# Halving two sums of the second FFN's input, splitting two tail weights earlier, and a first product in another order of its terms

## The chip, the cores and the metric

The kernel runs on one core of a Trainium2 chip, in one launch. The metric is device time in microseconds (us). The engines are TensorE (PE in the profile; its weight loads are PEld), VectorE (DVE), ScalarE (ACT), GpSimd (POOL) and SyncE (SP), which issues most of the transfers. Each engine works through its own list of instructions in order, and they meet only at semaphores.

## The reference, cut to what is computed

```python
def reference(x, ids, slots, ...):            # x: 8 x 128 tokens x 512, float32
    y = cond(x)                               # x @ W.T plus a gated low-rank part (8 experts, top 2)
    x = x + attn(y)                           # seven 512-wide terms in powers of a gate, plus
                                              # silu(y @ g.T) * (y @ u.T) @ d.T, hidden width 1248
    z = x @ W2.T + b + 2 * (x @ A[slot]) @ B[slot]        # cond2: the second FFN's input
    h1 = z @ w1.T + 2 * (z @ A1.T) @ B1.T                 # hidden width 1376
    h3 = z @ w3.T + 2 * (z @ A3.T) @ B3.T
    g = silu(h1) * h3
    return x + g @ w2.T + 2 * (g @ A2.T) @ B2.T
```

## The kernel before

Tokens lie along the free axis in two halves of 512 (h = 0, 1), features along the 128 partitions in chunks. Every float32 operand is split in two parts that TensorE multiplies fast: a high part, a rounded copy made by ScalarE (`copy`, L537), and a low part, the operand less its high part, made by VectorE (`lo`, L895). A product is three matmuls of 128x512: low weight by high operand, high by low, high by high (L1395 to L1397 in `product`, L1534 to L1536 in `seven`).

Both FFNs run as blocks of a 2x2 Strassen-like scheme with seven products, `p1` to `p7`, each of six matmuls (two chunks of depth, k = 0 and 1, three matmuls each). The second FFN's first block is `F2`, the next `F2 + 1`, its last `END`; after `END` comes a tail of ordinary products with three last down weights (`tail_w2(0..2)`, pieces `P_TAIL2 + j`). A block's partial sums travel: ScalarE copies p1's bank a to bank b (`copy_ab`, L673), on which `p2` (in bank a) and `p6` (in bank b) wait; it copies b to c after p6 (`copy_bc`), on which `p7` waits; it copies p5's bank e into T (`copy_e`), on which the next block's p5 waits; VectorE adds (`add_b`, L1098) ahead of `p3`, and `add_d` (L1102, after p7) ahead of `p4`.

The operands of F2 are made of the quadrants of the second FFN's input z: B11, B21 are its first half of tokens (depth chunks 0, 1 and 2, 3), B12, B22 the second half. `base2_out(h, c)` (L842) is ScalarE's copy, with bias, of chunk c from its bank, and counts `hi_base`. From them VectorE makes T1 = B11 - B12, T2 (L1045, into T[6:8]), T3 (L1041) and T4 (L1045); `t_hi` and `t_lo` split each for `p5`, `p6`, `p7`, `p4`, `quad_hi` and `quad_lo` split B11, B21, B22 for `p1`, `p2`, `p3`. Each of these works on both chunks of depth at once, 128x1024. TensorE waits on `t_ready` and `base_ready` by the counts in `T_READY` and `QUAD_READY`. `XS2` is the input of `base2`, two of whose chunks lie in the tile of T3.

Around END, pieces 0 to 2 of the tail get a low-rank addition on VectorE (`merge_piece`, L1270) and are then split by `tail2_hi` on ScalarE (L786) and `w_lo` on VectorE. `mul0` (L1114) and `mul1` (L1121) multiply by the silu, `tail_g_hi` and `tail_g_lo` split the result for the tail.

The start: 39 small matmuls on zeros (L1462) run while the first inputs come; the first real product then waits for x's low part (`x_ready`) and the first weight columns' low part (`first_ready`).

The order of everything is written out by hand; only the waits move it in time.

## Time and profile before

| | us |
|---|---|
| median of 3 runs | 443.14 (442.55, 443.14, 444.52) |
| the profiled execution, device time | 444.49 |
| its span | 442.6 |
| PE busy | 436.2 (99%) |
| DVE busy | 347.0 (78%) |
| ACT busy | 242.1 (55%) |
| mean granted TensorE clock | 0.996 |

All times below are counted from the start of the span. 1.9 us of the profiled execution's own time lie outside its span. A matmul of 512 columns is shown with 0.39 us since its pipeline fills and empties, but the next one starts 0.23 us after it. So a wait of TensorE is read from the distance between two starts.

### The profile page before, as it was taken

Reading aid. Unit: us, or ns where it says so; the run is one execution under the profiler, and the core shown is the slowest. Engines: PE = TensorE matmul, PEld = TensorE weight load, DVE = VectorE, ACT = ScalarE, POOL = GpSimd, SP = SyncE. Lnnn points to the kernel's source line nnn. Section 1 sums busy time; section 2 is a strip of 40 time slices with the busy share of each in tenths; the row PEclk is TensorE's granted clock in tenths of the full one; section 3 lists DMA queues with packets and bytes.
Section 4 is the critical chain, followed back from the end, with each engine's and each line's share of the span. In section 5 each row is a group of like instructions: output and inputs, shape, how many; then the busy total and the mean of one; then the engine's idle time right before and its main releaser. Section 6 shows DMA issues by size and latency. Waiting matters only on the chain.

```text
span 442.6 us, 5657 instructions
## 1 busy us (share of the span) xinstructions
PE 436.2 (99%) x1969; PEld 358.4 (81%) x1969; DVE 347.0 (78%) x518; ACT 242.1 (55%) x361; POOL 40.6 (9%) x64
## 2 busy tenths in 40 slices
PE   8999999999999999999999999999999999999987
PEld 7788888888888888888887887788888888888776
DVE  4856699667889778988799678799998799888543
ACT  6455443436666456564675558576655667654410
POOL 1003200000000100004300000010001011000000
PEclk9999999999999999999999999999999999999989
DMA  8504900045565556556450033154545444461004
GB/s 273 164 0 153 245 2 1 12 120 117 120 133 158 150 123 145 122 127 200 117 172 21 18 91 71 45 99 122 112 117 114 96 113 99 114 137 56 0 9 183
DMA packets 22172, 47.26 MB, mean 107 GB/s; under 512 B 2881, under 2 KB 4945, under 8 KB 22145
## 3 DMA queue, kind: packets, MB, share of 16 engines
q1 hardware_dynamic: 16992, 32.51, 24.4%
q0 software_dynamic: 5152, 14.39, 17.8%
q8 instruction: 16, 0.26, 0.3%
q14 instruction: 12, 0.09, 0.1%
HBM read 37.98 MB, written 2.10 MB: 91 GB/s over the span
## 4 chain that ended last, share of the span: by engine, by line
PE 87%; DVE 7%; ACT 5%; issue 1%; DVEq 0%
PE PS L1534 20%; PE PS L1535 20%; PE PS L1536 20%; PE PS L1395 8%; PE PS L1396 8%; PE PS L1397 8%; DVE HT L895 1%; ACT HT L537 1%; ACT G L537 1%; PE PS L1462 1%; DVE G L895 1%; PE PS L1650 1%; DVE X L1313 1%; ACT WU L537 1%; DVE raw L1268 1%
## 5 line engine op out<-in xcount | busy, mean ns | idle before, releaser
L1534 PE MATMUL PS<-HT,WU 128*128 128x512 f32 x294 | 115.0, 391 | 0.7 <-ACT PS L537 0.7
L1535 PE MATMUL PS<-HT,WU 128*128 128x512 f32 x294 | 114.5, 390 | 0.0
L1536 PE MATMUL PS<-HT,WU 128*128 128x512 f32 x294 | 114.4, 389 | 0.0
L537 ACT ACTIVATE WU<-raw 128x256 fp32r<-128x256 f32 (+2 forms) x60 | 56.4, 940 | 29.3 <-PE PS L1536 17.0
L895 DVE TENSOR_TENSOR WU<-raw,WU 128x256 fp32r<-128x256 f32 (+2 forms) x61 | 65.0, 1065 | 4.8 <-ACT WU L537 4.7
L537 ACT ACTIVATE PS<-PS 128x512 f32<-128x512 f32 x58 | 33.9, 584 | 61.4 <-PE PS L1536 37.8
L1534 PEld LDWEIGHTS PS<-HT,WU 128*128 128x128 f32 x294 | 55.2, 188 | 13.4 <-ACT PS L537 1.2
L1536 PEld LDWEIGHTS PS<-HT,WU 128*128 128x128 f32 x294 | 55.2, 188 | 11.7
L537 ACT ACTIVATE G<-T 128x512 fp32r<-128x512 f32 (+3 forms) x62 | 49.5, 810 | 27.0 <-DVE T L1136 14.0
L1535 PEld LDWEIGHTS PS<-HT,WU 128*128 128x128 f32 x294 | 55.2, 188 | 10.9
L895 DVE TENSOR_TENSOR G<-T,G 128x512 fp32r<-128x512 f32 (+3 forms) x59 | 53.1, 915 | 12.2 <-ACT G L537 11.6
L1534 PE MATMUL PS<-G,WU 128*128 128x512 f32 x112 | 43.6, 389 | 0.0
L1535 PE MATMUL PS<-G,WU 128*128 128x512 f32 x112 | 43.6, 389 | 0.0
L1536 PE MATMUL PS<-G,WU 128*128 128x512 f32 x112 | 43.6, 389 | 0.0
L692 ACT ACTIVATE T<-PS 128x512 f32<-128x512 f32 x42 | 24.9, 593 | 12.8 <-PE PS L1536 12.8
L1102 DVE TENSOR_TENSOR T<-PS,T 128x512 f32<-128x512 f32 x29 | 19.9, 688 | 14.6 <-PE PS L1536 14.6
L1098 DVE TENSOR_TENSOR PS<-PS,T 128x512 f32<-128x512 f32 x29 | 20.2, 696 | 11.9 <-ACT T L537 9.6
L1395 PE MATMUL PS<-G,WU 128*128 128x512 f32 x68 | 26.5, 390 | 0.0
L1397 PE MATMUL PS<-G,WU 128*128 128x512 f32 x68 | 26.5, 389 | 0.0
L1396 PE MATMUL PS<-G,WU 128*128 128x512 f32 x68 | 26.5, 389 | 0.0
L1395 PE MATMUL PS<-G 128*128 128x512 f32 (+1 forms) x63 | 24.5, 390 | 1.9 <-DVE G L895 1.9
L506 POOL DMA_DIRECT2D raw<-in_parts x14 | 12.1, 862 | 145.5 <-DMA raw<-in_parts 145.5
(163 smaller groups left out, 693.3 us busy)
## 6 DMA issues: line engine op xcount, KB each, us to landing
raw<-in_pieces SPq DMA_DIRECT2D x73, 256.0 KB, 3.0
raw<-in_parts SPq DMA_DIRECT2D x14, 512.0 KB, 3.8
raw<-delta POOLq DMA_DIRECT2D x13, 512.0 KB, 5.6
raw<-in_parts POOLq DMA_DIRECT2D x14, 384.0 KB, 5.2
X<-in_x SPq DMA_DIRECT2D x8, 256.0 KB, 5.7
raw<-in_pieces SPq DMA_DIRECT2D x14, 128.0 KB, 2.5
out_x<-X SPq DMA_DIRECT2D x7, 256.0 KB, 2.0
su_raw<-in_stk_up POOLq DMA_DIRECT2D x6, 192.0 KB, 5.7
```

The lines of the kernel that those rows point to most:

```text
L506: pool.dma_start(raw_flat[:, at:at + 768], parts[q][:, 1024:1792], accum_op=ALU.add).then_inc(sum_two[k], 16)
L537: return nc.scalar.activation(o, i, ACT.Copy)
L692: nc.scalar.activation(T[:, h, :], bank, ACT.Silu).then_inc(silu[h], 1)
L895: return V.tensor_tensor(dst, full, f32(hi), ALU.subtract)
L1098: V.tensor_tensor(bank_b(q), bank_b(q), T[:, 4, :], ALU.add).then_inc(added_b, 1)
L1102: V.tensor_tensor(T[:, 5, :], bank_c(q), T[:, 4, :], ALU.add).then_inc(added_d, 1)
L1395: pe.matmul(o, w[:, 1, cols], xx[:, 0, :], start=start, stop=False)
L1396: pe.matmul(o, w[:, 0, cols], xx[:, 1, :], start=False, stop=False)
L1397: return pe.matmul(o, w[:, 0, cols], xx[:, 0, :], start=False, stop=stop)
L1534: pe.matmul(bank, w[:, 1, cols], hi, start=start and kc == 0, stop=False, skip_group_check=not start)
L1535: pe.matmul(bank, w[:, 0, cols], low, start=False, stop=False, skip_group_check=not start)
L1536: mm = pe.matmul(bank, w[:, 0, cols], hi, start=False, stop=kc == 1, skip_group_check=not start)
```

## The change

Four edits.

1. At F2, T2, T3 and the split of B22 are made per chunk of depth (k = 0, then k = 1), each step 128x512. Chunk 0 is worked on between `base2_out(1, 2)` and `base2_out(1, 3)` on ScalarE. T4 stays whole and is split ahead of `copy_e(F2)` on ScalarE and of `add_b(F2)` on VectorE. The inputs of base2 that lay in T3's tile move to T4's.
2. On TensorE, `p2(F2 + 1)` no longer stands between `p5(F2)` and `p6(F2)`; `p5(F2 + 1)` stands between `p6(F2)` and `p7(F2)` instead, and `p2(F2 + 1)` goes back into its own block.
3. In the block END, the splits of tail weights 0 and 1 and the addition of piece 2 come ahead of `copy_e(END)` and `add_b(END)`; before, they stood behind the block. Weight 2 is still split behind it.
4. The very first product is issued as high by high, high by low, low by high, each with its own wait.

No matmul is added or taken away. VectorE has six instructions more, ScalarE three, all at F2.

```diff
--- before.py
+++ after.py
@@ -230,7 +230,7 @@
         TERM = [[G[:, 2 * m + h] for m in range(ORDERS + 1)] for h in range(HALVES)]
         H = [[HT[:, (B11, B21)[c // 2], c % 2] for c in range(KC)], [HT[:, (B12, B22)[c // 2], c % 2] for c in range(KC)]]
 
-        XS2 = [[HT[:, T1 + k // 2, k % 2] for k in range(KC)], [HT[:, T3, 0], HT[:, T3, 1], G[:, 10], G[:, 11]]]
+        XS2 = [[HT[:, T1 + k // 2, k % 2] for k in range(KC)], [HT[:, T4, 0], HT[:, T4, 1], G[:, 10], G[:, 11]]]
         W2 = [G[:, 2 * k] for k in range(KC)]
         A2S = G[:, 8]
         B2S = DW
@@ -363,6 +363,10 @@
 
             return KC * (HALVES + h) + c + 1
 
+        def t_count(k):
+
+            return 6 + 3 * k
+
         def unit(s, c):
             return C1 * s + c
 
@@ -729,6 +733,9 @@
                 copy_bc(q)
                 if F2 < q <= END - 2:
                     delta_hi(q + 2)
+                if q == END:
+                    for j in range(2):
+                        tail2_hi(j)
                 if odd:
                     t23_hi(s, c)
                 elif up and is_up(q) and c < TAIL:
@@ -761,8 +768,7 @@
                 if q in SU_AT:
                     su_hi(SU_AT[q])
                 if q == END:
-                    for j in range(3):
-                        tail2_hi(j)
+                    tail2_hi(2)
                     for h in range(HALVES):
                         tail_g_hi(s, c + 1, h)
 
@@ -845,6 +851,14 @@
             def quad_hi(op, n):
                 act.wait_ge(hi_base, n)
                 copy(HT[:, op, :, 0, :], HFQ[1][op]).then_inc(hi_quad, 1)
+
+            def quad_half_hi(op, k, n):
+                act.wait_ge(hi_base, n)
+                copy(HT[:, op, k, 0, :], HFQ[1][op][:, k, :]).then_inc(hi_quad, 1)
+
+            def t_half_hi(op, k, src, n):
+                act.wait_ge(t_made, n)
+                copy(HT[:, op, k, 0, :], src).then_inc(hi_t, 1)
 
             low_hi(0)
             low_hi(1)
@@ -863,16 +877,20 @@
             base2_out(1, 1)
             t_hi(T1, HFQ[1][B11], 5, 5)
             delta_hi(F2 + 2)
-            base2_out(1, 2)
-            base2_out(1, 3)
-
-            copy_ab(F2)
-            t_hi(T2, T[:, 6:8, :], 6, 6)
-            copy_ab(F2 + 1)
-            t_hi(T3, HFQ[1][B12], 7, 7)
-            quad_hi(B22, base2(1, 3))
+            for k in range(2):
+                base2_out(1, 2 + k)
+                if k:
+                    copy_ab(F2)
+                else:
+                    quad_half_hi(B22, k, base2(1, 2 + k))
+                t_half_hi(T2, k, T[:, 6 + k, :], t_count(k))
+                if k:
+                    copy_ab(F2 + 1)
+                t_half_hi(T3, k, HFQ[1][B12][:, k, :], t_count(k) + 1)
+                if k:
+                    quad_half_hi(B22, k, base2(1, 2 + k))
+            t_hi(T4, HFQ[1][B21], 11, 10)
             copy_e(F2)
-            t_hi(T4, HFQ[1][B21], 8, 8)
             block_silu(F2, 0)
             copy_bc(F2)
             block_silu(F2, 1)
@@ -1182,6 +1200,10 @@
                 if q < END:
                     sums(q + 1)
                     part1_lo(q + 1)
+                else:
+                    for j in range(2):
+                        w_lo(P_TAIL2 + j, tail_w2(j))
+                    merge_piece(2)
                 if odd:
                     t23_lo(s, c)
                 elif up and is_up(q) and c < TAIL:
@@ -1221,10 +1243,8 @@
                     for j in range(2):
                         merge_piece(j)
                 if q == END:
-                    merge_piece(2)
                     mul0(s, c + 1)
-                    for j in range(3):
-                        w_lo(P_TAIL2 + j, tail_w2(j))
+                    w_lo(P_TAIL2 + 2, tail_w2(2))
                     for h in range(HALVES):
                         tail_g_lo(s, c + 1, h)
 
@@ -1347,6 +1367,14 @@
                 dve.wait_ge(hi_quad, n)
                 lo(HT[:, op, :, 1, :], q2[op], HT[:, op, :, 0, :]).then_inc(base_ready, 1)
 
+            def quad_half_lo(op, k, n):
+                dve.wait_ge(hi_quad, n)
+                lo(HT[:, op, k, 1, :], q2[op][:, k, :], HT[:, op, k, 0, :]).then_inc(base_ready, 1)
+
+            def t_half_lo(op, k, src, n):
+                dve.wait_ge(hi_t, n)
+                lo(HT[:, op, k, 1, :], src, HT[:, op, k, 0, :]).then_inc(t_ready, 1)
+
             mask_low(0)
             mask_low(1)
             quad_lo(B11, 1)
@@ -1364,16 +1392,21 @@
             dve.wait_ge(hi_base, base2(1, 1))
             t_add(q2[B11], q2[B11], q2[B12])
             t_lo(T1, q2[B11], 5)
-            dve.wait_ge(hi_base, base2(1, 3))
-            t_neg(T[:, 6:8, :], q2[B11], q2[B22])
-            t_add(q2[B12], q2[B22], q2[B12])
-            t_lo(T2, T[:, 6:8, :], 6)
-            dve.wait_ge(t_made, 6)
-            t_neg(q2[B21], T[:, 6:8, :], q2[B21])
-            t_lo(T3, q2[B12], 7)
-            quad_lo(B22, 3)
+            for k in range(2):
+                n = t_count(k)
+                dve.wait_ge(hi_base, base2(1, 2 + k))
+                t_neg(T[:, 6 + k, :], q2[B11][:, k, :], q2[B22][:, k, :])
+                t_add(q2[B12][:, k, :], q2[B22][:, k, :], q2[B12][:, k, :])
+                if k == 0:
+                    quad_half_lo(B22, k, 3)
+                t_half_lo(T2, k, T[:, 6 + k, :], 6 + 2 * k)
+                dve.wait_ge(t_made, n)
+                t_neg(q2[B21][:, k, :], T[:, 6 + k, :], q2[B21][:, k, :])
+                t_half_lo(T3, k, q2[B12][:, k, :], 7 + 2 * k)
+                if k:
+                    quad_half_lo(B22, k, 4)
+            t_lo(T4, q2[B21], 10)
             add_b(F2)
-            t_lo(T4, q2[B21], 8)
             add_d(F2)
             mul1(1, 0)
             for q in range(F2 + 1, END + 1):
@@ -1462,10 +1495,25 @@
                 pe.matmul(PB[LOGITS[1]][:, 0:P], warm[:], warm[:], start=True, stop=True)
 
 
+            def first_product():
+
+                bank = PB[BASE1[0][0]]
+                pe.wait_ge(hi_x, 1)
+                pe.wait_ge(hi_first, 1)
+                pe.matmul(bank, CW[0][:, 0, chunk(0)], XS[0][0][:, 0, :], start=True, stop=False)
+                pe.wait_ge(x_ready, 1)
+                pe.matmul(bank, CW[0][:, 0, chunk(0)], XS[0][0][:, 1, :], start=False, stop=False)
+                pe.wait_ge(first_ready, 1)
+                pe.matmul(bank, CW[0][:, 1, chunk(0)], XS[0][0][:, 0, :], start=False, stop=False)
+
             def base_0(k, between=None):
-                pe.wait_ge(x_ready, x_count(0, k))
-                pe.wait_ge(*((w_ready, P_CW + k + 1) if k else (first_ready, 1)))
+                if k:
+                    pe.wait_ge(x_ready, x_count(0, k))
+                    pe.wait_ge(w_ready, P_CW + k + 1)
                 for o in range(KC):
+                    if k == 0 and o == 0:
+                        first_product()
+                        continue
                     if k == 0 and o == 1:
                         pe.wait_ge(w_ready, P_CW + 1)
                     if o == 2 and between:
@@ -1537,8 +1585,8 @@
                 return mm
 
 
-            T_READY = {0: {"p5": 1, "p6": 3, "p7": 4}, F2: {"p5": 5, "p6": 6, "p7": 7, "p4": 8}}
-            QUAD_READY = {"p1": 1, "p2": 2, "p3": 3}
+            T_READY = {0: {"p5": 1, "p6": 3, "p7": 4}, F2: {"p5": 5, "p6": 8, "p7": 9, "p4": 10}}
+            QUAD_READY = {"p1": 1, "p2": 2, "p3": 4}
 
             def product_of(q, weight, op, bank, start):
                 def moving(kc):
@@ -1606,9 +1654,9 @@
                     merge_piece(1)
                 if q == END:
                     merge_piece(2)
-                p5(q)
                 if q != F2 + 1:
-                    p2(q)
+                    p5(q)
+                p2(q)
                 p7(q)
                 if q < END and q != LAST:
                     p1(q + 1)
@@ -1741,8 +1789,8 @@
             p1(F2 + 1)
             p2(F2)
             p5(F2)
-            p2(F2 + 1)
             p6(F2)
+            p5(F2 + 1)
             p7(F2)
             p3(F2)
             p4(F2)
```

ScalarE from the last bank copies of base2 to `copy_e(F2)`, before. HF25 to HF29 are float copies of z's quadrants (HF25_52 is B11, HF27_53 B21, HF29_54 B12, HF28_55 B22), HT_49 the split operands, and PS<-PS waiting for p1_done is `copy_ab`, first of F2, then of F2 + 1:

```order
L655 ACTIVATE delta<-PS 128x1024 [waits merge_done,lora_ready]
L842 ACTIVATE HF28_55<-PS,sm 128x512 [waits base_done] x2
L537 ACTIVATE PS<-PS 128x512 [waits p1_done,hi_base]
L537 ACTIVATE HT_49<-T 128x2x512 [waits t_made]
L537 ACTIVATE PS<-PS 128x512 [waits p1_done,hi_base]
L537 ACTIVATE HT_49<-HF29_54 128x2x512 [waits t_made]
L537 ACTIVATE HT_49<-HF28_55 128x2x512 [waits hi_base]
L537 ACTIVATE T<-PS 128x512 [waits p5_done,added_d]
L537 ACTIVATE HT_49<-HF27_53 128x2x512 [waits t_made]
```

The same place now:

```order
L848 ACTIVATE HF28_55<-PS,sm 128x512 [waits base_done]
L541 ACTIVATE HT_49<-HF28_55 128x512 [waits hi_base]
L541 ACTIVATE HT_49<-T 128x512 [waits t_made]
L541 ACTIVATE HT_49<-HF29_54 128x512 [waits t_made]
L848 ACTIVATE HF28_55<-PS,sm 128x512 [waits base_done]
L541 ACTIVATE PS<-PS 128x512 [waits p1_done,hi_base]
L541 ACTIVATE HT_49<-T 128x512 [waits t_made]
L541 ACTIVATE PS<-PS 128x512 [waits p1_done,hi_base]
L541 ACTIVATE HT_49<-HF29_54 128x512 [waits t_made]
L541 ACTIVATE HT_49<-HF28_55 128x512 [waits hi_base]
L541 ACTIVATE HT_49<-HF27_53 128x2x512 [waits t_made]
L541 ACTIVATE T<-PS 128x512 [waits p5_done,added_d]
```

Between the two copies of bank (1, 2) and (1, 3) three splits now stand, two of which wait for sums (t_made); `copy_ab(F2)` still comes right behind the second.

TensorE's products at F2, first matmul of each with its waits, from `p1(F2 + 1)` on (the other five matmuls of each are left out), before:

```order
L1534 MATMUL PS<-HT,WU 128x512 [waits hi_base,w_ready]
...
L1534 MATMUL PS<-HT,WU 128x512 [waits base_ready,copied_ab,w_ready]
...
L1534 MATMUL PS<-HT,WU 128x512 [waits t_ready,hi_base,w_ready]
...
L1534 MATMUL PS<-HT,WU 128x512 [waits copied_ab,w_ready]
...
L1534 MATMUL PS<-HT,WU 128x512 [waits t_ready,copied_ab,w_ready]
...
L1534 MATMUL PS<-HT,WU 128x512 [waits t_ready,copied_bc]
...
L1534 MATMUL PS<-HT,WU 128x512 [waits base_ready,added_b]
```

Now:

```order
L1582 MATMUL PS<-HT,WU 128x512 [waits hi_base,w_ready]
...
L1582 MATMUL PS<-HT,WU 128x512 [waits base_ready,copied_ab,w_ready]
...
L1582 MATMUL PS<-HT,WU 128x512 [waits t_ready,hi_base,w_ready]
...
L1582 MATMUL PS<-HT,WU 128x512 [waits t_ready,copied_ab,w_ready]
...
L1582 MATMUL PS<-HT,WU 128x512 [waits copied_e,w_ready]
...
L1582 MATMUL PS<-HT,WU 128x512 [waits t_ready,copied_bc]
...
L1582 MATMUL PS<-HT,WU 128x512 [waits base_ready,added_b]
```

Before, the order was p1(F2 + 1), p2(F2), p5(F2), p2(F2 + 1), p6(F2), p7(F2), p3(F2); now p1(F2 + 1), p2(F2), p5(F2), p6(F2), p5(F2 + 1), p7(F2), p3(F2). The product between p5(F2) and p6(F2) is gone, and one that waits for copied_e stands ahead of p7(F2).

VectorE in the block END, from `mul0` of the chunk before, before. L1098 is `add_b`, L1102 `add_d`, L1274 `merge_piece`, G<-raw a tail weight's low part:

```order
L1114 SCALAR_TENSOR_TENSOR T<-PS,T 128x512 [waits g_ready,silu0,p4_done]
L1098 TENSOR_TENSOR PS<-PS,T 128x512 [waits copied_e,copied_bc]
L895 TENSOR_TENSOR G<-T,G 128x512 [waits hi_g] x2
L1102 TENSOR_TENSOR T<-PS,T 128x512 [waits p7_done]
L1121 SCALAR_TENSOR_TENSOR T<-T 128x512 [waits g_ready,silu1,added_d]
L1274 SCALAR_TENSOR_TENSOR raw<-PS,raw 128x512 [waits merge_done,raw_in0]
L1114 SCALAR_TENSOR_TENSOR T<-PS,T 128x512 [waits g_ready,silu0,p4_done]
L895 TENSOR_TENSOR G<-raw,G 128x512 [waits hi_w] x3
L895 TENSOR_TENSOR G<-T,G 128x512 [waits hi_g] x2
```

Now:

```order
L1132 SCALAR_TENSOR_TENSOR T<-PS,T 128x512 [waits g_ready,silu0,p4_done]
L913 TENSOR_TENSOR G<-raw,G 128x512 [waits hi_w] x2
L1294 SCALAR_TENSOR_TENSOR raw<-PS,raw 128x512 [waits merge_done,raw_in0]
L1116 TENSOR_TENSOR PS<-PS,T 128x512 [waits copied_e,copied_bc]
L913 TENSOR_TENSOR G<-T,G 128x512 [waits hi_g] x2
L1120 TENSOR_TENSOR T<-PS,T 128x512 [waits p7_done]
L1139 SCALAR_TENSOR_TENSOR T<-T 128x512 [waits g_ready,silu1,added_d]
L1132 SCALAR_TENSOR_TENSOR T<-PS,T 128x512 [waits g_ready,silu0,p4_done]
L913 TENSOR_TENSOR G<-raw,G 128x512 [waits hi_w]
L913 TENSOR_TENSOR G<-T,G 128x512 [waits hi_g] x2
```

Two weight splits and one addition moved from behind `add_d` to ahead of `add_b`.

## Rows read from the trace of the kernel before

**Rows 1.** Page, part 1: busy time and share of the span, instructions.
```profile
PE 436.2 (99%) x1969; PEld 358.4 (81%) x1969; DVE 347.0 (78%) x518; ACT 242.1 (55%) x361; POOL 40.6 (9%) x64
```

**Rows 2.** Waits of PE: line, releaser, us in total, times, longest.
```profile
PE PS L1395 <- DVE G L895: 1.9, 1, 1.9
...
PE PS L1534 <- ACT PS L537: 0.7, 1, 0.7
```

**Rows 3.** Timeline, PE, end: start, us, line, operation, count [idle before <-releaser].
```profile
419.31 0.39 PE L1536 MATMUL PS<-HT,WU 128*128 128x512 f32 x1
421.61 0.50 PE L1395 MATMUL PS<-G 128*128 128x512 f32 x1 [1.91 <-DVE G L895]
...
422.64 0.57 PE L1396 MATMUL PS<-G 128*128 128x512 f32 x1
...
426.29 0.39 PE L1396 MATMUL PS<-G 128*128 128x512 f32 x1
```

**Rows 4.** Windows, PE: stretch, us, busy (instructions), granted clock, DMA, GB/s.
```profile
422.70:426.10 3.40, 3.40 (x10) 0.50 0.03 5
```

**Rows 5.** Timeline, VectorE, the block END.
```profile
415.06 0.70 DVE L1098 TENSOR_TENSOR PS<-PS,T 128x512 f32<-128x512 f32 x1 [2.14 <-ACT T L537]
415.67 1.28 DVE L895 TENSOR_TENSOR G<-T,G 128x512 fp32r<-128x512 f32 x2
417.02 0.69 DVE L1102 TENSOR_TENSOR T<-PS,T 128x512 f32<-128x512 f32 x1
...
420.87 1.89 DVE L895 TENSOR_TENSOR G<-raw,G 128x512 fp32r<-128x512 f32 x3
```

**Rows 6.** Timeline, ScalarE, the block END.
```profile
412.96 0.58 ACT L537 ACTIVATE PS<-PS 128x512 f32<-128x512 f32 x1 [2.61 <-DVE T L1114]
414.36 0.60 ACT L537 ACTIVATE T<-PS 128x512 f32<-128x512 f32 x1 [0.82 <-PE PS L1536]
...
418.87 1.14 ACT L537 ACTIVATE G<-raw 128x512 fp32r<-128x512 f32 x2
```

**Rows 7.** Timeline, PE, the block F2.
```profile
270.68 0.39 PE L1534 MATMUL PS<-HT,WU 128*128 128x512 f32 x1
...
275.89 0.39 PE L1536 MATMUL PS<-HT,WU 128*128 128x512 f32 x1
277.01 0.50 PE L1534 MATMUL PS<-HT,WU 128*128 128x512 f32 x1 [0.73 <-ACT PS L537]
277.36 0.40 PE L1535 MATMUL PS<-HT,WU 128*128 128x512 f32 x1
```

**Rows 8.** Timeline, ScalarE, the block F2.
```profile
268.41 1.26 ACT L842 ACTIVATE HF<-PS,sm 128x512 f32<-128x512 f32 x2
269.58 0.58 ACT L537 ACTIVATE PS<-PS 128x512 f32<-128x512 f32 x1
...
274.81 1.05 ACT L537 ACTIVATE HT<-HF 128x1024 fp32r<-128x1024 f32 x1
...
276.38 0.58 ACT L537 ACTIVATE PS<-PS 128x512 f32<-128x512 f32 x1
```

**Rows 9.** Timeline, VectorE, the block F2.
```profile
267.63 1.23 DVE L895 TENSOR_TENSOR HT<-HF,HT 128x1024 fp32r<-128x1024 f32 x1 [1.13 <-ACT HT L537]
269.70 1.23 DVE L1045 SCALAR_TENSOR_TENSOR T<-HF,HF 128x1024 f32<-128x1024 f32 x1 [0.84 <-ACT HF L842]
```

**Rows 10.** Groups by line and form, ScalarE, 264 to 442 us: busy, mean ns | idle before.
```profile
L537 ACT ACTIVATE G<-T 128x512 fp32r<-128x512 f32 x10 | 6.0, 626 | 8.2 <-DVE T L1136 8.2
L842 ACT ACTIVATE HF<-PS,sm 128x512 f32<-128x512 f32 x3 | 1.9, 679 | 0.0
```

**Rows 11.** Timeline, PE, the start.
```profile
1.11 4.34 PE L1462 MATMUL PS<-warm 128*128 128x128 bf16 x39 [1.11 <-DVE warm L958]
5.28 0.77 PE L1395 MATMUL PS<-HT,G 128*128 128x512 f32 x1
```

**Rows 12.** Timeline, VectorE, the start.
```profile
4.85 0.28 DVE L895 TENSOR_TENSOR G<-raw,G 128x128 fp32r<-128x128 f32 x1
```

## The prediction

> **What bounds the kernel now.** The page first: PE is busy 99% of the span [rows 1]. No matmul is added or removed, so the change can only pay where PE waits, or where its clock is low. The list of PE's waits has two of size [rows 2]: 1.9 us at L1395, ended by a split on VectorE, and 0.7 us at L1534, ended by a copy of ScalarE. The timeline gives their places: ahead of the tail behind END [rows 3] and at p7(F2) [rows 7].
>
> I price a wait by the distance between starts. The 23 steps from 270.68 to 275.89 take 5.21 us [rows 7], so 0.227 each. After a wait the next start follows 0.35 us behind instead (277.01 to 277.36), 0.12 more. So the wait at F2 costs 277.01 - 275.89 - 0.23 + 0.12 = **1.0 us**. The one at the tail costs 421.61 - 419.31 - 0.23 + 0.12 = **2.2 us**, and it is not alone: behind it a window has a granted clock of 0.50, the lower level of 1.2 GHz [rows 4]. The nine steps from 422.64 to 426.29 take 3.65 us there [rows 3] where nine at the full clock take 2.05, **1.6 us** more. The 1.1 us hole at F2 had no such sequel: its next step is already short.
>
> **The tail (edit 3).** The wait ended when VectorE had made the first low weight: it began its three splits only at 420.87 [rows 5], behind all of END's work. Now two of them stand ahead of `add_b(END)`. What is late next?
>
> ScalarE copies b to c until 412.96 + 0.58 = 413.54 [rows 6], then does the two splits, 0.63 us each with 0.52 between starts (two in 1.14, [rows 6]; a single one [rows 10]): they end at 414.1 and 414.6. `copy_e(END)` began at 414.36 and now begins at about 414.5, harmless. VectorE stood idle 2.14 us ahead of its row at 415.06 [rows 5]. It can split weight 0 from 414.1, and then queues weight 1, the addition of piece 2 and `add_b`, at 0.60 each (two in 1.28, 0.68 the single one): starts at 414.12, 414.72, 415.32 and 415.92, so `add_b` ends at 415.92 + 0.70 = 416.62 instead of 415.76. p3(END) needs it. Its first matmul starts eleven steps before the last of p4 at 419.31, at 416.82: covered, but by only 0.2 us; without that cover each 0.1 us late costs 0.1 us.
>
> The two low parts of g follow (1.28 us, next start 1.2 behind the first): 416.52 to 417.72. `add_d(END)` therefore starts at 417.72 instead of 417.02 and ends at 418.41. p4(END) waits for it, and would start five steps before 419.31, at 418.18. It starts at 418.45: 0.27 + 0.12 = **0.4 us of new wait**. Piece 2's own split needs its addition (416.0 now), ScalarE's turn at about 419, and VectorE behind `mul0(END)`. p4 ends at 420.1, so `mul0` at 420.8, weight 2's low part at 421.4, the last two low parts at 422.2 and 422.8. The tail begins at 419.9 with weights 0 and 1, for 24 matmuls or 5.4 us, until 425.4. Nothing waits there any more, with 3 us in hand.
>
> Sum for the tail: -2.2 - 1.6 + 0.4 = **-3.4 us**. The 1.6 is there only if no hole of this kind is left; 0.4 us is well under the 1.1 us that left the clock alone.
>
> The Trainium skill, "TensorE: Matmul & The Clock Gate", section "Terms", puts the price of a low clock at the throttled time times (1 - K/N), with K/N a half here. By that the 3.4 us window [rows 4] would be worth 1.7, and the sum 0.1 us better; the steps measured are what I use.
>
> **F2 (edits 1 and 2).** The wait at p7(F2) came because nothing stood between p6(F2) and p7(F2) while ScalarE copied b to c (276.38, 0.58 us, [rows 8]). p5(F2 + 1) now covers that with 1.4 us of work: **-1.0 us**. But the halves move other things, and these are the terms I trust least to be free.
>
> ScalarE before: both last bank copies back to back from 268.41 in 1.26 us, then `copy_ab(F2)` at 269.58, done at 270.16 [rows 8], half a microsecond ahead of p2(F2) at 270.68 [rows 7]. Now, between the two bank copies:
> - bank copy (1, 2): 268.41 to 269.09 (0.68, [rows 10]).
> - split of B22's half: 269.1 to 269.75 (0.63).
> - T2's half waits for VectorE, which is free at 267.63 + 1.23 = 268.86 [rows 9] and needs the bank copy. It forms T2's half from 269.12 to 269.81 (0.69, the duration of a 128x512 row at 417.02 [rows 5]; 1.23 was the whole, [rows 9]). ScalarE: 269.85 to 270.48.
> - T3's half is formed by 270.41, split from 270.45; the next may start 0.52 behind.
> - bank copy (1, 3) starts at 270.98, `copy_ab(F2)` 0.57 behind it at 271.56, and ends 0.58 later, at **272.15 instead of 270.16**.
>
> p2(F2) waits for exactly that copy, and no product that is ready stands ahead: the start 270.68 becomes 272.18. Cost 1.50 + 0.12 = **+1.6 us**.
>
> Next, p5(F2) 273.66, p6(F2) 275.02. The latter needs T2 whole, t_ready 8. VectorE works through halves at 0.60 a start: from 270.32 B22's low half, T2's low half, B21's subtraction, T3's low half, then chunk 1: T2 formed by 273.41, ScalarE's high half done at 274.07, low half 274.11 to 274.80. In time by 0.2 us. Then p5(F2 + 1) could start at 276.39, but waits for `copied_e` of F2. ScalarE has, after T2's half: `copy_ab(F2 + 1)` 273.97, T3's half 274.45, B22's half 274.98, T4 whole at 275.51 (1.05, [rows 8]), and only then `copy_e(F2)` at 276.46 to 277.06. p5(F2 + 1) starts at 277.10: 0.71 + 0.12 = **+0.8 us**. p7(F2) at 278.6 finds `copy_bc` done at 278.0, p3 at 279.9 finds `add_b` done at 278.8 behind T4's low part, p4 at 281.3 `add_d` at 280.8.
>
> Sum for F2: -1.0 + 1.6 + 0.8 = **+1.4 us**. Bounds: if ScalarE's handovers were free, `copy_ab(F2)` would come 0.2 sooner; if p5(F2 + 1) met `copied_e` ready, 0.8 less, so +0.4 at the least. If T2's low half comes 0.3 late it is +1.7. Later blocks keep their distances to F2's end, since what they wait for follows PE.
>
> A rule speaks against halves. The Trainium skill, "VectorE: DVE Perf Modes", section "The TRN2 errata", says that operations reading SBUF pay a fixed extra cost per instruction, whatever their size. The rows agree: two of 0.69 against one of 1.23 is 0.15 more for each of six splits, of which 0.07 is left at 0.60 a start. By the full 0.15, T2's last half would come 0.4 later than worked out, and the sum for F2 be +1.6.
>
> **The start (edit 4).** The first product starts at 5.28 where the 39 small matmuls end (the row of 39 ends at 5.45 with its last one's drain) [rows 11]. VectorE's low part ended at 4.85 + 0.28 = 5.13 [rows 12], so nothing waited for it: 0 here. Bounds: no loss, since the same three matmuls follow; at most 0.5 us gained when inputs come later than here, for the high parts are ready that much before the low ones. I take 0.
>
> **Sum.** -3.4 + 1.4 + 0 = -2.0 us against the profiled execution's 444.49, so 442.5; its span would be 440.6. The median of the runs shown, 443.14, is 1.35 us under the profiled execution. I take the same difference off it: **441.1 us**. A measurement of this kernel can tell about 0.5% (2.2 us) from no change.
>
> **Rivals.**
> - *The clock falls at F2 instead.* The new hole at p2(F2) is 272.18 - 270.45 = 1.7 us between starts, between the 1.1 that kept the clock [rows 7] and the 2.3 that lost it [rows 3]. Price: the same 1.6, of which 0.8 is swallowed by the wait of p5(F2 + 1), whose release does not hang on PE. Net -1.2: 441.9.
> - *The timed runs had no low clock at the end.* The lowest two (442.55, 443.14) lie 1.4 to 1.9 us under the profiled execution, about what the low clock is worth, and the third, 444.52, equals it. If the median is such a run, the tail gives only 1.8: -0.4, so 442.7.
> - *Slower.* Both together, as one mechanism: whether a hole loses the clock depends on more than its length. If fewer than half of the runs lost it at the tail and more than half of the changed ones lose it at F2, the sum is -1.8 + 1.4 + 0.8 = +0.4, 443.5; with nothing swallowed, 444.3. For it: the spread of the three runs. Against it: the hole at F2 is the shorter one.
> - *F2 costs little*: the two new waits don't show, because the scalar chain runs closer than my handovers. Then -3.4 + 0.4 = -3.0, 440.1. Against it: two of the splits wait for sums that do not exist before the bank copy.
>
> **Chances.** Forecast 0.45, clock falls at F2 0.22, no low clock before 0.15, slower 0.08, F2 costs little 0.10. The forecast has 0.6 us of its own to either side. The range that leaves out 2 in 10 is 439.9 to 443.2. Faster by over 0.5% means under 440.9: nearly all of the last case and a third of the forecast, 0.27. Slower by over 0.5% means above 445.4, which not even the slower rival reaches: 0.05 for what I have not seen. Within 0.5%: 0.68.
>
> **What would show it.** Right: PE's wait of 1.9 us is gone from its list and no stretch has a clock of 0.50 behind END; p4(END) waits some 0.4 us; `copy_ab(F2)` ends near 272.2 and PE waits for it, then again for the copy of bank e ahead of p5(F2 + 1); p7(F2) doesn't wait. Wrong: a window with clock 0.50 between 272 and 280; a wait of p3(END) for `add_b`; p2(F2) starting near 270.7; a first product that starts before the small matmuls end.

## The result, and the profile after

| | before | changed |
|---|---|---|
| median of 18 runs each, us | 443.51 (442.55 to 444.72) | 442.26 (441.76 to 442.73) |
| ratio, 95% interval | | 0.9967 (0.9958 to 0.9976) |
| profiled execution, device time | 444.49 | 442.73 |
| its span | 442.6 | 441.0 |

The change gains a third of a per cent, 1.25 us between the medians, where 2.0 were forecast. 442.26 lies in the range of 439.9 to 443.2, and 1.2 us above the 441.1 of the forecast. The 18 times of the kernel before lie in two groups of nine, 442.55 to 443.16 and 443.87 to 444.72, and their median in the gap between them; the 18 of the changed kernel lie in one. The page's row on busy time stands where [rows 1] stood, with six instructions more on VectorE and three on ScalarE:

```profile
PE 435.2 (99%) x1969; PEld 357.4 (81%) x1969; DVE 347.8 (79%) x524; ACT 242.1 (55%) x364; POOL 40.6 (9%) x64
```

The list of PE's waits (us in total, times, longest) answers to [rows 2]:

```profile
PE PS L1582 <- issue: 1.4, 1, 1.4
PE PS L1495 <- DVE warm L976: 1.1, 1, 1.1
PE PS L1582 <- ACT T L541: 0.6, 1, 0.6
```

The wait of 1.9 us ahead of the tail is gone, and so is the one of 0.7 us at p7(F2). Two others stand in their place. The first has no releaser in the list ("issue"). PE's timeline gives the place of both, p2(F2) and p5(F2 + 1), where [rows 7] had one hole:

```profile
270.82 0.39 PE L1584 MATMUL PS<-HT,WU 128*128 128x512 f32 x1
272.60 0.47 PE L1582 MATMUL PS<-HT,WU 128*128 128x512 f32 x1 [1.40 <-issue]
272.91 0.39 PE L1583 MATMUL PS<-HT,WU 128*128 128x512 f32 x1
...
276.58 0.39 PE L1584 MATMUL PS<-HT,WU 128*128 128x512 f32 x1
277.57 0.47 PE L1582 MATMUL PS<-HT,WU 128*128 128x512 f32 x1 [0.61 <-ACT T L541]
```

ScalarE's timeline there shows why, beside [rows 8]. The first and the fifth row are the copies of banks (1, 2) and (1, 3), the sixth (L541, PS<-PS) is `copy_ab(F2)`. It ends at 271.91 + 0.59 = 272.50, and p2(F2) starts at 272.60. The row at 276.86 is `copy_e(F2)`; it ends at 277.43, and p5(F2 + 1) starts at 277.57:

```profile
268.77 0.67 ACT L848 ACTIVATE HF<-PS,sm 128x512 f32<-128x512 f32 x1
269.48 0.63 ACT L541 ACTIVATE HT<-HF 128x512 fp32r<-128x512 f32 x1
270.20 0.63 ACT L541 ACTIVATE HT<-T 128x512 fp32r<-128x512 f32 x1
270.81 0.63 ACT L541 ACTIVATE HT<-HF 128x512 fp32r<-128x512 f32 x1
271.35 0.67 ACT L848 ACTIVATE HF<-PS,sm 128x512 f32<-128x512 f32 x1
271.91 0.59 ACT L541 ACTIVATE PS<-PS 128x512 f32<-128x512 f32 x1
273.82 0.63 ACT L541 ACTIVATE HT<-T 128x512 fp32r<-128x512 f32 x1 [1.31 <-DVE T L1063]
...
276.86 0.57 ACT L541 ACTIVATE T<-PS 128x512 f32<-128x512 f32 x1
```

At the end, VectorE's timeline against [rows 5]: two weights' low parts from 415.97, piece 2's addition, `add_b` at 417.79, the low parts of g, and `add_d` only then, at 419.58:

```profile
415.97 1.29 DVE L913 TENSOR_TENSOR G<-raw,G 128x512 fp32r<-128x512 f32 x2 [1.18 <-ACT G L541]
417.19 0.68 DVE L1294 SCALAR_TENSOR_TENSOR raw<-PS,raw 128x512 f32<-128x512 f32 x1
417.79 0.69 DVE L1116 TENSOR_TENSOR PS<-PS,T 128x512 f32<-128x512 f32 x1
418.38 1.28 DVE L913 TENSOR_TENSOR G<-T,G 128x512 fp32r<-128x512 f32 x2
419.58 0.69 DVE L1120 TENSOR_TENSOR T<-PS,T 128x512 f32<-128x512 f32 x1
```

PE's timeline there, against [rows 3]: p4(END) starts at 420.33, 0.48 behind the last of p3, right after `add_d` ends at 420.27. The tail's first matmul (L1428, 421.80) follows p4's last without a hole:

```profile
419.85 0.40 PE L1584 MATMUL PS<-HT,WU 128*128 128x512 f32 x1
420.33 0.51 PE L1582 MATMUL PS<-HT,WU 128*128 128x512 f32 x1
420.67 0.39 PE L1583 MATMUL PS<-HT,WU 128*128 128x512 f32 x1
...
421.58 0.39 PE L1584 MATMUL PS<-HT,WU 128*128 128x512 f32 x1
421.80 0.39 PE L1428 MATMUL PS<-G 128*128 128x512 f32 x1
```

The windows behind it, against the clock of 0.50 in [rows 4]:

```profile
419.70:423.10 3.40, 3.31 (x15) 1.00 0.00 0
423.10:430.00 6.90, 6.90 (x32) 1.00 0.04 15
```

Where the 1.6 us between the two spans come from, by starts of the same matmuls in the two executions. A hole is the idle time that PE's timeline shows and the 0.39 us of the matmul before it (1.40 + 0.39 = 1.79). It costs its distance between starts less the usual 0.23, and the refill, by which the next start is late:

| stretch | before | changed | difference |
|---|---|---|---|
| last matmul of p1(F2 + 1) | 270.45 | 270.82 | +0.37, all from the start of the program |
| holes at F2 | 1.12 and a refill | 1.79, 1.00 and two refills | +1.49 |
| p4(END) | on time | 0.48 and a refill | +0.37 |
| hole ahead of the tail | 2.30 and a refill | none | -2.2 |
| low clock in the tail | 9 steps in 3.65 | none | -1.6 |

The sum is -1.57. The +0.37 arises at the start: behind the small matmuls the steps take 0.43 us, as those at a granted clock of 0.50 in the tail do, up to 6.27 in the one execution and up to 7.0 in the other. That this is not the change's own is likely and not shown. Edit 2 alone, whose start is the old one, had steps of 0.43 us up to 6.64 and was 0.2 us late by it.

### The profile page after: what moved, and what is told of

It is laid out like the page before. It is cut to its first block, busy times and chain, and to the rows that moved or that the text cites. A ratio compares the mean times of both kernels' runs of the same rounds, so it can differ in the third digit from the quotient of the medians.

```text
span 441.0 us, 5666 instructions
## 1 busy us (share of the span) xinstructions
PE 435.2 (99%) x1969; PEld 357.4 (81%) x1969; DVE 347.8 (79%) x524; ACT 242.1 (55%) x364; POOL 40.6 (9%) x64
## 4 chain that ended last, share of the span: by engine, by line
PE 91%; DVE 5%; ACT 2%; issue 1%; DVEq 0%; ACTq 0%
PE PS L1582 20%; PE PS L1583 20%; PE PS L1584 20%; PE PS L1428 9%; PE PS L1430 9%; PE PS L1429 9%; PE PS L1495 1%; PE PS L1698 1%; DVE HT L913 1%; ACT WU L541 1%; DVE raw L1288 1%; DVE G L913 0%; ACT HT L541 0%; DVE raw L1294 0%; PE PS L1706 0%
## 5 line engine op out<-in xcount | busy, mean ns | idle before, releaser
L541 ACT ACTIVATE WU<-raw 128x256 fp32r<-128x256 f32 (+2 forms) x60 | 56.3, 939 | 29.3 <-PE PS L1584 17.0
L541 ACT ACTIVATE PS<-PS 128x512 f32<-128x512 f32 x58 | 33.9, 584 | 61.5 <-PE PS L1584 37.9
L541 ACT ACTIVATE G<-T 128x512 fp32r<-128x512 f32 (+3 forms) x62 | 49.4, 809 | 28.4 <-DVE T L1154 14.0
L1428 PE MATMUL PS<-G,WU 128*128 128x512 f32 x68 | 26.5, 390 | 0.0
L1584 PEld LDWEIGHTS PS<-G,WU 128*128 128x128 f32 x112 | 21.0, 188 | 4.4
```

What stands on the lines that cost most here:

```text
L541: return nc.scalar.activation(o, i, ACT.Copy)
L1428: pe.matmul(o, w[:, 1, cols], xx[:, 0, :], start=start, stop=False)
L1584: mm = pe.matmul(bank, w[:, 0, cols], hi, start=False, stop=kc == 1, skip_group_check=not start)
```

## The experiments

The first four kernels ran on one chip, the next four and the last three likewise, each time with runs of the kernel before among them. The mean granted clock of each run was recorded, and it is 0.996 in a run with a low stretch inside PE's work, 0.999 or 1.0 in one without. I give the runs by that.

**Edit 3 alone.** On both engines two splits, and on VectorE the addition, ahead of the copy of e and of `add_b`:

```diff
+                if q == END:
+                    for j in range(2):
+                        tail2_hi(j)
...
+                else:
+                    for j in range(2):
+                        w_lo(P_TAIL2 + j, tail_w2(j))
+                    merge_piece(2)
...
```

> The kernel before with edit 3 alone (tail weights 0 and 1 split, and piece 2 added, ahead of the last block's additions). My theory, two terms. The hole of 2.3 us ahead of the tail goes and p4(END) waits 0.4 us instead: -1.8 us in every run. And the low clock behind that hole, which the kernel before has in about half of its runs (its 18 times lie in two groups of nine, around 442.9 and 444.3), never comes: another -1.4 to -1.6 in those. So all runs lie in one group, near 442.9 - 1.8 = 441.1, and the medians differ by about 2.4 us, ratio 0.9945 (0.993 to 0.996). Profile: no stretch of clock 0.50 ahead of the end of PE's work, wait list without the 1.9 us. Rival (the low clock has nothing to do with the hole): the runs stay in two groups, both 1.8 us lower, ratio 0.996 with the same spread. Rival (edit 3 delays p3(END) too): a wait at p3(END) and less than 1.5 us gained in the lower group.

Measured: 441.43 us (440.72 to 441.54, 8 runs), ratio 0.9941 (0.9920 to 0.9961). No run has the low clock; of the 31 runs of the kernel before beside it 18 have it (median 444.42) and 13 have not (442.54). The two groups are thus the clock's. The gain is 3.0 us on the low ones and 1.1 on the others, where 1.8 was expected. The 0.7 us between are not missing in the tail, as the profiled execution shows. It is 0.53 us late when the last matmul of p1(F2 + 1) starts, at 270.98 for 270.45 before. Near 9 us its timeline has holes that the kernel before has not, the first of them this:

```profile
8.95 0.39 PE L1419 MATMUL PS<-HT,WR 128*16 128x512 f32 x1
9.46 0.39 PE L1417 MATMUL PS<-HT,WR 128*8 128x512 f32 x1
```

From that matmul of p1(F2 + 1) to the end of the span it takes 168.7 us, the kernel before 172.2, of which 1.6 are the low clock: 1.9 gained. What makes the holes at 9 us, and how many of the eight runs have them, is open. PE's timeline has the same hole at p4(END) as the changed kernel, and nothing at p3(END):

```profile
418.48 0.40 PE L1540 MATMUL PS<-HT,WU 128*128 128x512 f32 x1
418.96 0.51 PE L1538 MATMUL PS<-HT,WU 128*128 128x512 f32 x1
```

**Edits 1 and 2 alone.** The kernel before with the halves and the products' order of F2; tail and start as before.

```diff
+            for k in range(2):
+                base2_out(1, 2 + k)
...
-            p2(F2 + 1)
             p6(F2)
+            p5(F2 + 1)
```

> The kernel before with edits 1 and 2 (sums and splits at F2 per half of the depth, p5(F2 + 1) between p6(F2) and p7(F2)). My theory: the same two new waits as in the changed kernel, 1.8 us between starts at p2(F2) and 1.0 us at p5(F2 + 1), in place of 1.1 us at p7(F2): +1.5 us, slower, ratio 1.0034 (1.002 to 1.005), in both of the two groups of runs, since the hole at the tail stays. Rival (the halves cost nothing, the loss is elsewhere): ratio 1.000. Rival (the longer hole at F2 makes the clock fall in part of the runs): a third group, up to 0.8 us above, and a stretch of clock 0.50 between 272 and 280 us.

Measured: 444.93 us (443.68 to 446.51, 12 runs), ratio 1.0036 (1.0016 to 1.0056). Six of the runs have the low clock; where in the kernel, no trace of them shows. Like with like: without it 443.99 against 442.54, with it 445.94 against 444.42, so +1.45 and +1.52. The part of the change at F2 is a loss of 1.5 us, as worked out. The waits in its profile are the changed kernel's two and the old one ahead of the tail:

```profile
PE PS L1424 <- DVE G L911: 1.9, 1, 1.9
PE PS L1563 <- issue: 1.4, 1, 1.4
PE PS L1491 <- DVE warm L974: 1.1, 1, 1.1
PE PS L1563 <- ACT T L541: 0.6, 1, 0.6
```

The profiled execution is one that kept its clock behind a hole of 2.30 us, the same as in [rows 3] (PE's timeline, and the window behind it):

```profile
420.56 0.39 PE L1565 MATMUL PS<-HT,WU 128*128 128x512 f32 x1
422.86 0.50 PE L1424 MATMUL PS<-G 128*128 128x512 f32 x1 [1.91 <-DVE G L911]
```
```profile
423.10:426.50 3.40, 3.40 (x16) 1.00 0.03 5
```

**Edit 4 alone.**

```diff
...
+                pe.matmul(bank, CW[0][:, 0, chunk(0)], XS[0][0][:, 0, :], start=True, stop=False)
+                pe.wait_ge(x_ready, 1)
+                pe.matmul(bank, CW[0][:, 0, chunk(0)], XS[0][0][:, 1, :], start=False, stop=False)
+                pe.wait_ge(first_ready, 1)
+                pe.matmul(bank, CW[0][:, 1, chunk(0)], XS[0][0][:, 0, :], start=False, stop=False)
...
```

> The kernel before with edit 4 alone (first product: high by high, then high by low, then low by high). My theory: the first product starts when the small matmuls end, as before; 0, ratio 1.000 (0.9993 to 1.0007). Rival: where the inputs come late, or where the clock rises early and the small matmuls end early, the first product starts up to 0.5 us sooner: up to -0.2 us in the median, ratio 0.9995.

Measured: 444.27 us (441.99 to 444.71, 12 runs), ratio 0.9995 (0.9975 to 1.0016); without the low clock 442.51 against 442.54. Nothing is seen, but 0.2 us could hide in this. The profile has the low clock at the same place as [rows 4]:

```profile
423.10:426.40 3.30, 3.30 (x9) 0.50 0.02 5
```

**Edit 2 alone.** The order of the products of the changed kernel, with sums and splits whole.

```diff
...
-            p2(F2 + 1)
             p6(F2)
+            p5(F2 + 1)
```

> The kernel before with edit 2 alone (TensorE: p5(F2 + 1) instead of p2(F2 + 1) around p6(F2), and behind it), sums and splits whole as before. My theory: the cover is right and the halves are what costs. p6(F2) finds T2 just ready (its low part ended at 273.3, start due 273.4), p5(F2 + 1) waits 0.2 us for the copy of bank e (0.3 us with the refill), p7(F2) still waits 0.4 us for the copy of b to c, since that stands behind T4's split and a silu on ScalarE (0.5 with the refill): 0.85 us of waits for 1.0 before, -0.2 us, ratio 0.9996. Rival (the loss of 1.5 us comes from the order of the products, not from the halves): +1 us or more, with the wait at p5(F2 + 1).

Measured: 443.08 us (442.32 to 444.58, 12 runs), ratio 0.9995 (0.9978 to 1.0012). The time can't tell 0.2 us here, PE's timeline can:

```profile
274.87 0.40 PE L1536 MATMUL PS<-HT,WU 128*128 128x512 f32 x1
275.26 0.47 PE L1534 MATMUL PS<-HT,WU 128*128 128x512 f32 x1
...
276.49 0.40 PE L1536 MATMUL PS<-HT,WU 128*128 128x512 f32 x1
277.09 0.50 PE L1534 MATMUL PS<-HT,WU 128*128 128x512 f32 x1 [0.20 <-ACT PS L537]
```

p5(F2 + 1) starts 0.39 and p7(F2) 0.60 behind, where 1.12 was: 0.8 us with the refills, for 1.0. So the order of the products costs nothing by itself, and the 1.5 us come with the halves. The halves in the old order of products were not run.

**The changed kernel with `copy_ab(F2)` early.** Is it enough to put the two bank copies back to back again?

```diff
-                base2_out(1, 2 + k)
-                if k:
-                    copy_ab(F2)
-                else:
+                if k == 0:
+                    base2_out(1, 2)
+                    base2_out(1, 3)
+                    copy_ab(F2)
```

> The changed kernel with ScalarE's copies of banks (1, 2) and (1, 3) and the copy of bank a to b of F2 back to back, ahead of the splits by halves. My theory: the wait at p2(F2) (1.8 us between starts) is only there because of that order and goes; but T2's second half is made as late as before on VectorE, so p6(F2) waits 1.9 us for it instead, and p5(F2 + 1) still waits 0.8: about +0.3 us against the changed kernel. What costs at F2 is then the chain of small steps between the engines, not one copy that stands wrong. Rival (the order of the two copies is all that is wrong): 1.6 us faster than the changed kernel, and no wait of more than 1 us left at F2. Against the kernel before: theory about ratio 0.997, rival 0.994.

Measured: 442.91 us (442.29 to 444.05, 12 runs), ratio 0.9980 (0.9964 to 0.9996): not faster than the changed kernel. The hole at p2(F2) is gone, and one stands ahead of p6(F2), ended by the low part of T2's second half on VectorE. The last two rows are the last matmul of p6(F2) and the first of p5(F2 + 1) (PE's timeline):

```profile
273.33 0.39 PE L1584 MATMUL PS<-HT,WU 128*128 128x512 f32 x1
275.53 0.47 PE L1582 MATMUL PS<-HT,WU 128*128 128x512 f32 x1 [1.80 <-DVE HT L913]
...
277.15 0.63 PE L1584 MATMUL PS<-HT,WU 128*128 128x512 f32 x1
277.78 0.77 PE L1582 MATMUL PS<-HT,WU 128*128 128x512 f32 x1
```

The rival falls: the halves make T2 whole too late, and an earlier copy only moves the wait. Both bank copies are done at 269.82, but VectorE forms T2's second half only at 273.31, since the six steps of chunk 0 stand ahead of it. Whether another order of VectorE's steps would save the halves was not tried. The wait of p5(F2 + 1) has shrunk in this execution to 0.2 us (0.63 between starts for 0.43), since PE ran at the low clock just there:

```profile
276.30:279.60 3.30, 3.30 (x8) 0.50 0.00 0
```

So the clock can fall behind a hole at F2 (2.19 us between starts) too. 2 of the 12 runs have the low clock, and this is one of them.

**The changed kernel with a longer hole at p2(F2).**

```diff
...
+                    for j in range(1, 7):
+                        nc.scalar.activation(unused[:, j:j + 1], warm[:, 0:1], ACT.Copy)
                     copy_ab(F2)
```

> The changed kernel with six tiny copies on ScalarE (128x1, about 0.1 to 0.2 us each) ahead of F2's copy of bank a to b, so that TensorE's hole at p2(F2) grows from 1.8 to some 2.6 us between starts, longer than the 2.3 us of the hole at the tail of the kernel before. Theory A (any hole of TensorE of that length can lose the clock, and the tail is nothing special): in a part of the runs, between a third and all, the mean granted clock falls to about 0.996, as it did in 18 of the 31 runs of the kernel before. Those runs are up to 1.6 us longer, of which 0.8 is swallowed by the next wait. The others are 0.8 to 1.6 us longer than the changed kernel from the hole itself. Theory B (the fall at the tail has another cause): all runs keep 0.999 or 1.0.

Measured: 442.50 us (441.79 to 444.04, 11 runs), ratio 0.9964 (0.9949 to 0.9978). The hole grew to 2.33 us (PE's timeline), as long as the one at the old tail:

```profile
269.85 0.39 PE L1586 MATMUL PS<-HT,WU 128*128 128x512 f32 x1
272.18 0.47 PE L1584 MATMUL PS<-HT,WU 128*128 128x512 f32 x1 [1.94 <-issue]
```

Two of the eleven runs have the low clock (443.11 and 444.04); the other nine have a median of 442.38. Theory B falls, since two runs lost the clock with no hole at the tail; no trace shows where in those two, as the profiled execution kept it. Of theory A, the share was expected higher, a third at the least. The expected price of the hole, 0.8 to 1.6 us, was wrong as well: the wait of p5(F2 + 1) shrank by as much as the first one grew, from 1.00 to 0.49 between starts.

**A way out at the end.** In the block END, `add_d` ahead of the low parts of g, on top of edit 3:

```diff
+                add_d(q)
                 if q == END:
                     for h in range(HALVES):
                         tail_g_lo(s, c, h)
-                add_d(q)
```

> The kernel before with edit 3 and, in the last block, the addition ahead of p4 (add_d) in front of the low parts of g instead of behind them. Theory: the 0.48 us between starts at p4(END) falls to 0.23 and with it the refill, 0.4 us, since the addition then only waits for p7(END); the low parts of g are needed 3 us later. So 441.0 us, 0.4 under edit 3 alone, ratio 0.993 to the kernel before. Rival (p4(END) waits for something else, or the low parts of g come late for the tail): the same time as edit 3 alone.

Measured: 440.71 us (440.27 to 441.39, 6 runs), ratio 0.9923 (0.9903 to 0.9943), 0.7 under edit 3 alone, where 0.4 was expected. But that ran on another chip, and its start was late. From the matmul ahead of the hole at p7(F2) to the end of the spans it is 162.81 us (from 276.02) against 163.25 (from 276.42), so 0.4 as expected. The hole at p4(END) is gone: `add_d` starts at 417.07, right behind p7's end, and the low parts of g follow it. VectorE's timeline:

```profile
415.97 0.69 DVE L1100 TENSOR_TENSOR PS<-PS,T 128x512 f32<-128x512 f32 x1
417.07 0.69 DVE L1104 TENSOR_TENSOR T<-PS,T 128x512 f32<-128x512 f32 x1 [0.41 <-PE PS L1540]
417.68 1.29 DVE L897 TENSOR_TENSOR G<-T,G 128x512 fp32r<-128x512 f32 x2
```

**And a way out at F2.** On top of that, with sums and splits whole:

```diff
-            p2(F2 + 1)
             p6(F2)
+            p2(F2 + 1)
...
             copy_e(F2)
-            t_hi(T4, HFQ[1][B21], 8, 8)
-            block_silu(F2, 0)
             copy_bc(F2)
+            t_hi(T4, HFQ[1][B21], 8, 8)
+            block_silu(F2, 0)
```

> As the previous kernel, and at F2, with sums and splits whole as in the kernel before, p2(F2 + 1) moved from ahead of p6(F2) to behind it, and ScalarE's copy of b to c right behind its copy of bank e, ahead of T4's split. Theory: p2(F2 + 1), which is ready, covers the copy of b to c. p6(F2) starts on time, p7(F2) on time, p4(F2) waits 0.2 to 0.3 us for its addition, which comes behind T4's low part on VectorE: 0.33 us of waits instead of 1.0, another -0.7 us, so about 440.4 us, ratio 0.9915. Rival (p6(F2) or p7(F2) then waits for T2's or T3's low part): 0.2 us or less gained at F2, with that wait in the list.

Measured: 439.95 us (439.67 to 440.34, 6 runs), ratio 0.9906 (0.9888 to 0.9925); about 440.4 was expected. All that is left at F2 is 0.35 instead of 0.23 at p4(F2) (PE's timeline):

```profile
278.47 0.39 PE L1540 MATMUL PS<-HT,WU 128*128 128x512 f32 x1
278.82 0.50 PE L1538 MATMUL PS<-HT,WU 128*128 128x512 f32 x1
```

**The changed kernel, that kernel, and that kernel with edit 4, on one chip.** No new edits.

> The changed kernel itself, on one chip with the kernel before, to set the groups of runs by clock beside each other. Theory: no run has a mean granted clock of 0.996; the kernel before has it in about half or more. Against the runs of before with the low clock it gains 2.0 us or a little more (1.6 of the clock, 0.4 of waits: 1.8 gained at the tail, 1.5 lost at F2, within what the start varies), against those without it 0.3 to 0.5 us. Rival (the clock is not what makes the two groups): the runs of the changed kernel lie in two groups as well.

> The kernel with the tail weights early, add_d ahead of the low parts of g, p2(F2 + 1) behind p6(F2) and the copy of b to c ahead of T4's split, beside the changed kernel on one chip. Theory: 2.3 us faster than the changed kernel (1.49 + 1.0 - 0.23 - 0.07 of waits at F2, 0.37 at p4 of the last block less what the start varies), near 440.0 us.

> The previous kernel with edit 4 (the first product's terms from high by high on). With no low clock at the tail the runs lie close together, so the edit can be told to 0.2 us. Theory: 0 (within 0.2 us), since the small matmuls end later than the first low parts. Rival: in runs whose clock is high early, the small matmuls end before the low parts are made, and the edit gains up to 0.3 us in those: 0.1 to 0.3 us in the median.

| kernel | median, us | with the low clock | without |
|---|---|---|---|
| before | 444.02 (17 runs) | 9 runs, 444.71 | 8 runs, 442.74 |
| changed | 442.42 (12 runs) | none | 442.42 |
| the fastest | 439.85 (6 runs) | none | 439.85 |
| the fastest with edit 4 | 440.21 (6 runs) | none | 440.21 |

The ratios to the kernel before are 0.9969 (0.9953 to 0.9985), 0.9917 (0.9895 to 0.9940) and 0.9920 (0.9898 to 0.9942). The change gains 2.3 us on the low runs and 0.3 on the others. The fastest kernel is 2.6 us under the changed one, for 2.3 expected. No gain of edit 4 is seen: with it the median lies 0.4 us higher, and the two sets of six overlap (439.61 to 440.38 and 439.74 to 440.39).

## Why the prediction was right, and where it was not

**The number.** 441.1 was forecast with 0.6 us to either side, and 442.26 is outside of that. It lies in the range because the range covered the rivals. It is nearest to two of them (441.9 and 442.7), and neither came as described: the clock never fell at F2, and the median of the kernel before is not a run without the low clock but lies between two groups. That the number came out in the range is in part luck. That the sums for the tail and for F2 came out is not, since the starts agree one by one.

**The tail.** Right to a tenth. `add_d` was to end 0.7 late and p4(END) to start at 418.45. F2's loss and the later start shift everything there by 1.87 us, so the measured 420.33 is 418.46. p3(END) was covered, as said. The tail's first matmul runs straight on.

**F2.** Right, both in the places and in the sizes. `copy_ab(F2)` was to end at 272.15 and does at 272.50, of which 0.37 is the later start. p5(F2 + 1) was to start at 277.10 and does at 277.57, 277.20 without the shift. The loss was to be 1.4 us, and is 1.49 by the starts and 1.5 in the runs of these edits alone. The rival of a cheap F2 is refuted by those. The extra fixed cost that the Trainium skill, "VectorE: DVE Perf Modes", section "The TRN2 errata", gives each instruction that reads SBUF was weighed as a rival size of this term. The trace agrees in the durations, 0.69 us each for two halves and 1.23 for the whole. But in a queue steps of this size start 0.60 apart (415.97 to 417.19 for two), the whole ones 1.14 (269.70 to 270.84 before), so of the 0.15 only 0.06 a pair is left, and T2's last low part came when worked out.

**The low clock.** This is the step that failed: "The median of the runs shown, 443.14, is 1.35 us under the profiled execution. I take the same difference off it." It took the 1.6 us of the clock as a part of every run of the kernel before. They are a part of the profiled one, and of 41 of the 70 runs that stood beside the experiments. The median of such a mixture lies between the groups, and the change takes the 1.6 from only one of them. In the 18 runs of the result the upper nine have a median of 444.22 and the lower nine of 442.93: 442.26 is 2.0 under the one and 0.7 under the other. The rival "The timed runs had no low clock at the end" named this with -0.4 for a run without it; the change gains 0.3 on those in the last experiment. On the runs like the profiled one the forecast was -2.0, and they show -2.3 there. The medians, 1.25 us apart, lie between the two cases. I had read the sign of it, two of the three times 1.4 to 1.9 us under the profiled one, and gave it too little weight.

**The clock at F2.** The rival did not happen: in none of the 30 runs of the changed kernel did the clock fall. That it can was shown with a hole of 2.19 us at F2 and, by the mean clock alone, with one of 2.33: 4 of 23 runs. The change's own hole there was 1.79 us.

**The start.** "so nothing waited for it: 0 here" was true of that execution and not of all. In the changed kernel's the low part of the first weights ended later, and the first product had begun already (VectorE's timeline, then PE's):

```profile
5.07 0.29 DVE L913 TENSOR_TENSOR G<-raw,G 128x128 fp32r<-128x128 f32 x1
```
```profile
5.21 0.78 PE L1503 MATMUL PS<-HT,G 128*128 128x512 f32 x1
```

In the fastest kernel without edit 4 the same part ended at 5.37 and the first product waited for it until 5.52. So the edit does cover a wait of up to 0.3 us, within the 0.5 of the bound. No time shows a gain from it. That what follows then waits for the clock or for inputs is argued, not shown. Nor is it settled whether the edit costs something: the short steps begin at 5.7 to 6.9 in the profiled executions without it and at 6.6 to 7.1 in those with it, but for one whose small matmuls ended 0.5 us sooner. The runs of edit 4 alone show no loss, 442.51 against 442.54.

## What to carry to other kernels

When runs of one kernel fall into two groups, find out what parts them before a profile's sum is set against a median: price a term that only some runs have by the share of runs that have it. Splitting a step in halves makes the first half early and the second late; ask which of the two the consumer waits for, and what stood behind the whole step in the engine's queue. Here a product that was ready, put behind the product whose result had to be copied, covered the copy better than finer steps did. And when a sum is set against a few runs, measure both from a matmul behind the start: in a kernel whose start varies by half a microsecond, the traces told 0.4 us where the medians did not.

## What the runs showed of the hardware

Behind a hole of 2.3 us between two matmul starts TensorE lost its clock in 41 of 70 runs of the same kernel (by the mean clock of each; the place is traced in one, and in one of edit 4 alone), while the other 29, and the profiled executions of edits 1 and 2 alone and of edit 2 alone, kept it behind the same hole. So the length of a hole doesn't decide alone. Where that hole is gone and none over 1.8 us stands in its place, none of 62 runs of five kernels lost it. With holes of about that length at F2, 2 of 11 and 2 of 12 runs lost it. Why the share is so much smaller there stays open. The Trainium skill, "TensorE: Matmul & The Clock Gate", section "What's actually happening", says that the monitor behind the clock runs free of the kernel's start, so that a change of clock comes at another place from run to run. The end of the low steps at the start, 6.27 in one execution and 7.0 in another, agrees. The place of the fall goes with the start rather than with the hole: it lies at 422.70 in the kernel before and at 423.02 with edit 4 alone, 1.09 and 1.23 us behind the end of the hole, but both 416.4 us behind the end of the slow steps at the start (6.27 and 6.6). The two executions that kept the clock behind the same hole had slow steps until 5.8 and 6.8. Four executions are few; that the same causes the two groups is likely, and no run here shows the monitor itself.

The two groups of the kernel before lie 1.8 to 2.0 us apart, more than the 1.6 that the slow steps cost. What the other 0.2 to 0.4 us are was not tried.
